# Heads stage: the order of VectorE's work within a slot

**Profile.** How to read it: one execution, slowest core, us unless ns; L and a number is a source line. 1 busy time by engine, 2 the same in 40 slices (tenths; PEclk the granted TensorE clock), 3 DMA queues, 4 the chain that set the end, 5 groups by cost and what they waited for, 6 DMA issues and landing times. The chain is left out here.

```text
span 469.5 us, 6424 instructions; the slowest of 8 cores (462.3 to 469.5 us)
## 1 busy us (share of the span) xinstructions
PE 413.4 (88%) x2214; PEld 318.8 (68%) x2216; DVE 365.0 (78%) x587; ACT 326.7 (70%) x514; POOL 209.4 (45%) x176
## 2 busy tenths in 40 slices
PE   6677899989989999999999999999999876794993
PEld 5435667767866787878787878878756665542772
DVE  6766978999758989999898989899756877826312
ACT  4477898999547888788787878788846841782321
POOL 4558889997016044434444434444407004442001
PEclk9767999999969999999999999999999995997898
DMA  5996200000000110110110011011000000000001
GB/s 102 286 195 132 59 2 0 1 0 1 2 0 0 24 23 24 23 24 23 24 23 10 14 25 22 24 23 25 1 1 1 1 0 2 0 1 1 0 0 24
DMA packets 13955, 13.43 MB, mean 29 GB/s; under 512 B 8482, under 2 KB 9698, under 8 KB 13922
## 3 DMA queue, kind: packets, MB, share of 16 engines
q1 hardware_dynamic: 11618, 6.72, 7.0%
q0 software_dynamic: 2304, 6.29, 5.9%
HBM read 14.82 MB, written 0.29 MB: 32 GB/s over the span
## 5 line engine op out<-in xcount | busy, mean ns | idle before, releaser
L1075 DVE TENSOR_TENSOR heads_PTl<-heads_T_ps,heads_PTh 128x512 fp32r<-128x512 f32 x128 | 83.8, 688 | 10.1 <-ACT heads_PTh L970 10.1
L1070 DVE CUSTOM_DVE_ANT_0 heads_neg<-layer_S_ps,program_mask 128x1024 f32<-128x1024 f32 x64 | 77.8, 1220 | 10.0 <-PE layer_S_ps L872 9.3
L970 ACT ACTIVATE heads_PTh<-heads_T_ps 128x512 fp32r<-128x512 f32 x128 | 69.2, 590 | 22.1 <-PE heads_T_ps L884 21.9
L979 ACT ACTIVATE heads_P<-heads_neg,heads_nmax 128x1024 f32<-128x1024 f32 x64 | 74.1, 1157 | 12.8 <-DVE heads_nmax L1070 10.4
L269 POOL TENSOR_TENSOR first_y<-first_y,first_e 128x1024 f32<-128x1024 f32 x31 | 73.6, 2397 | 6.4 <-ACT first_e L531 5.9
L872 PE MATMUL layer_S_ps<-heads_x_cols,heads_y_st 128*128 128x512 f32 x256 | 70.7, 399 | 3.3 <-DVE heads_y_st L1033 2.6
L884 PE MATMUL heads_T_ps<-program_ident,heads_P 128*128 128x128 f32 x512 | 68.4, 274 | 2.0 <-DVE heads_PTl L1075 1.9
L884 PEld LDWEIGHTS heads_T_ps<-program_ident,heads_P 128*128 128x128 f32 x512 | 59.4, 140 | 12.9 <-DVE heads_PTl L1075 4.9
L872 PEld LDWEIGHTS layer_S_ps<-heads_x_cols,heads_y_st 128*128 128x128 f32 x256 | 47.1, 188 | 18.5 <-DVE heads_y_st L1033 5.6
L895 PE MATMUL heads_O_ps<-heads_PTh,heads_x_rows 128*128 128x512 f32 x128 | 56.6, 442 | 0.0
L895 PE MATMUL heads_O_ps<-heads_PTl,heads_x_rows 128*128 128x512 f32 x128 | 50.6, 395 | 0.0
(11 more groups left out here) (382 smaller groups left out, 779.2 us busy)
## 6 DMA issues: line engine op xcount, KB each, us to landing
program_adjT<-in_adjT_dram POOLq DMA_DIRECT2D x8, 512.0 KB, 10.1
heads_rB<-row_dram SPq DMA_DIRECT2D x14, 256.0 KB, 3.9
program_mask<-in_adj_dram POOLq DMA_DIRECT2D x8, 256.0 KB, 19.7
program_wT<-in_WhT_dram SPq DMA_DIRECT2D x2, 256.0 KB
program_w_twice<-in_L_gnn_Wh_dram SPq DMA_DIRECT2D x2, 256.0 KB
program_x<-in_x_dram SPq DMA_DIRECT2D x1, 256.0 KB, 3.8
first_y<-in_HT_dram SPq DMA_DIRECT2D x1, 256.0 KB, 5.9
first_raw_h<-in_H_dram SPq DMA_DIRECT2D x1, 256.0 KB, 6.2
```

Source lines behind the costliest of these rows:

```text
L970: act.activation(PTh[n % 4][:, :], t_bank(t_item(n // 8, n % 8))[:, :], ACT.Copy).then_inc(pt_hi, 1)
L979: act.activation(P[c % 2][:, i % 4, :], neg[i % 2][:, :], ACT.Exp, bias=nmax[:, i % 2, :], scale=-1.0, accum_out=den[c % 2][:, i % 4:i % 4 ...
L1070: dve.tensor_tensor_reduce(neg[i % 2][:, :], S_ps[r % 2][:, :], k.mask[:, i, :], -1.0, 3.0e38, ALU.add, ALU.min, nmax[:, i % 2, :]).then_i ...
L1075: dve.tensor_tensor(PTl[n % 4][:, :], t_bank(t_item(n // 8, n % 8))[:, :], PTh[n % 4][:, :].bitcast(F32), ALU.subtract).then_inc(pt_lo, 1)
```

**Timings so far.**

| | before |
|---|---|
| time, median of 3 runs | 471.86 us (471.12 to 472.55) |
| profiled execution: time, span of its slowest core | 471.23 us, 469.5 us |
| spans of the eight cores | 462.3 to 469.5 us |
| busy share of the span: PE, DVE, ACT, POOL | 88%, 78%, 70%, 45% |
| busy from 280 to 305 us, of 25.00: PE, DVE, ACT, POOL | 24.36, 22.99, 20.39, 11.45 us |
| granted TensorE clock from 205 to 330 us | 1.00 of full speed |
| VectorE idle before the masked maxima (L1070), in all | 10.0 us, 9.3 of it until scores came |
| VectorE idle before the lo subtractions (L1075), in all | 10.1 us, until hi came |
| ScalarE's copy of half of `att` (L965) | 0.63 us for one |

**Task.**

```python
def gat_layer(x, graph, W, b):
    h = x @ W
    s = jnp.einsum('bnd,bmd->bnm', h, h) * graph
    s = jnp.where(s == 0.0, NEG_INF, s)
    a = jax.nn.softmax(s, axis=2)
    return jnp.einsum('bnm,bmd->bnd', a, h) + b
heads = jax.vmap(lambda W, b: gat_layer(flow_x, graph, W, b))(Wh, bh)
cat = jnp.moveaxis(heads, 0, 2).reshape(B, N, H * D)
x = jax.nn.leaky_relu(cat, negative_slope=0.01)
```

**Patch.** VectorE's order within a slot becomes lo of the first block, masked maximum, lo of the second block. The normalisation `att` still comes between the two lo's, now behind the maximum. Instructions, operands and waits are the same ones, and the orders of the other engines are untouched.

```diff
                 u, i = s // NT, s % NT
-                if s < SLOTS:
-                    r = item(u, i)
-                    wait(dve, exp_done, s - 1)
-                    dve.wait_ge(s_filled, r)
-
-                    dve.tensor_tensor_reduce(neg[i % 2][:, :], S_ps[r % 2][:, :], k.mask[:, i, :], -1.0, 3.0e38,
-                                             ALU.add, ALU.min, nmax[:, i % 2, :]).then_inc(s_taken, 1)
                 for n in (2 * s - 10, 2 * s - 9):
                     if 0 <= n < BLOCKS:
                         dve.wait_ge(pt_hi, n + 1)
                         dve.tensor_tensor(PTl[n % 4][:, :], t_bank(t_item(n // 8, n % 8))[:, :], PTh[n % 4][:, :].bitcast(F32),
                                           ALU.subtract).then_inc(pt_lo, 1)
-                        if s % 4 == 1 and n == 2 * s - 10:
+                    if n == 2 * s - 10:
+                        if s < SLOTS:
+                            r = item(u, i)
+                            wait(dve, exp_done, s - 1)
+                            dve.wait_ge(s_filled, r)
+                            dve.tensor_tensor_reduce(neg[i % 2][:, :], S_ps[r % 2][:, :], k.mask[:, i, :], -1.0, 3.0e38,
+                                                     ALU.add, ALU.min, nmax[:, i % 2, :]).then_inc(s_taken, 1)
+                        if s % 4 == 1 and 0 <= n < BLOCKS:
                             take((s - 9) // 4)
```

**Outcome.**

| | before | after |
|---|---|---|
| time, median (range) of 4 runs, side by side | 471.49 us (470.96 to 472.55) | 522.42 us (522.03 to 524.28) |
| profiled execution: span of its slowest core | 469.5 us | 520.8 us |
| busy share of the span: PE, DVE, ACT, POOL | 88%, 78%, 70%, 45% | 83%, 71%, 63%, 40% |
| busy from 280 to 305 us, of 25.00: PE, DVE, ACT | 24.36, 22.99, 20.39 us | 21.18, 19.03, 15.94 us |

The account below looks back on a forecast made before the run. The prediction took a one-slot loop through VectorE and ScalarE as the bound: 3.65 us plus some 0.3, about 3.95 against 3.03 before, over 58 steps 53 us, a few steps perhaps taking some off; 522 us forecast, range 506 to 538.

Parts of the forecast that it names:

- the four links in a row: Heads stage, per slot: maximum to exponential 1.25 us, exponential to hi 1.16, hi with handover 0.59, lo 0.60; taken as 3.65.
- ScalarE's Prelu and its copy of half of att: On ScalarE, 0.69 and 0.63 us, each in the loop once in four slots: some 0.3 us per slot.
- VectorE's other work: On VectorE, second lo, att, acc and reciprocal were to fit into its wait for hi, adding nothing to the slot.
- The slot of 3.95 us on average: Heads stage: a slot was to become about 3.95 us, against 3.03 between maxima before the change.
- The sum, 58 steps of 3.95 less 3.03: From slot 5 to slot 63 the loop holds; the longer slots were to add 53 us.
- TensorE would wait about a quarter of each slot: TensorE in the heads stage: idle about a quarter of each slot; more lost if its granted clock fell from 1.00.
- The way to the other side: Hi ahead of the exponential, loop not binding: earlier lo saves most of VectorE's 10.1 us idle, about 463 us; faster 0.02.

**Why the prediction was right, and where its terms were off.**

The cause: the new order closes a dependency loop of one slot through two engines. (Hi is ScalarE's rounded copy of a turned block, lo is VectorE's remainder of the same block.) The maximum stands behind the first lo, that lo needs its hi, ScalarE makes that hi behind the exponential of the slot before, and that exponential needs the maximum of the slot before. In the changed kernel each link starts when the one ahead is ready, and a plain slot takes 3.62 us (maximum at 302.20, the next at 305.82). Shown three ways: moving only ScalarE's exponential out of that path, with VectorE's new order kept, brought 522.4 us down to 488.4; a spare 0.62 us copy in the path made it 548.1; the same copy outside the path left it at 521.4.

Point by point:

- That the slot cannot be shorter than the four links in a row, forecast as 3.65 us in a plain slot: 3.62 measured. From maximum to exponential it is 1.25, from there to hi 1.15, to lo 0.61, and to the next maximum 0.61. The forecast had added the links up to 3.60 and put 0.05 on top for a second handover between the engines; both handovers were already in the links, and 0.02 was missing.
- That ScalarE's Prelu and its copy of half of att lie in the path once in four slots each, forecast as some 0.3 us per slot from row durations of 0.69 and 0.63. Shown for both, at other prices. The slot with the Prelu took 4.21 us, 0.59 more than a plain one. The copy falls into two slots of each head. In the one without a projection the slot took 4.28 us (maxima at 294.29 and 298.57), 0.66 more: the copy itself starts 1.27 behind the exponential where hi or Prelu starts 1.15 behind it, and hi follows 0.53 later. In the other it is hidden. That is 0.23 us per slot on average.

```profile
294.29 1.22 DVE L1075 CUSTOM_DVE_ANT_0 heads_neg<-layer_S_ps,program_mask 128x1024 f32<-128x1024 f32 x1
298.57 1.22 DVE L1075 CUSTOM_DVE_ANT_0 heads_neg<-layer_S_ps,program_mask 128x1024 f32<-128x1024 f32 x1
```
```profile
295.55 1.15 ACT L979 ACTIVATE heads_P<-heads_neg,heads_nmax 128x1024 f32<-128x1024 f32 x1 [1.41 <-DVE heads_nmax L1075]
296.82 0.63 ACT L965 ACTIVATE heads_att_below<-heads_att 64x512 f32<-64x512 f32 x1
297.35 1.06 ACT L970 ACTIVATE heads_PTh<-heads_T_ps 128x512 fp32r<-128x512 f32 x2
```

- That VectorE's other work (second lo, att, acc, reciprocal) fits into its wait for hi: it does in most slots, and not in the one with the next head's projection. There the projection's lo (1.23 us), which the forecast did not list, comes on top, and VectorE works without a gap until the first lo at 314.22. That slot took 4.80 us, by VectorE's own work and not by the loop. This step was wrong in one slot of eight, and costs 0.15 us per slot on average.
- The slot of 3.95 us on average: 3.99 measured, from four plain slots of a head at 3.62, two at 4.21, one at 4.28 and one at 4.80. That it came so near is luck in part: the 0.23 us of Prelu and copy fell short of the 0.3, and the uncounted 0.15 of the projection filled the gap.
- The sum, 58 steps of 3.95 less 3.03, so 53 us: it came out near the measured 51 by errors that cancel. The 3.03 was a mean over all 64 slots with the five short ones at the start; from the sixth maximum on, the kernel before needs 184.6 us for 58 steps (148.20 to 332.8), 3.18 each, and the changed kernel 231.6 (150.31 to 381.9), 3.99 each. That is 47 us. The step into the sixth slot, not counted, made some 3 more: its maximum came at 148.20 before and waited for the first lo until 150.31 after, from nearly the same start (141.8 and 140.9).
- That TensorE would wait about a quarter of each slot, and might lose its clock by it: from 205 to 380 us it idled 27.8 of 175 us, about a sixth, and its granted clock stayed 1.00 in every 25 us stretch, the higher of its two levels (2.4 GHz). That risk didn't come about.
- The way to the other side, hi running ahead of the exponential and lo saving VectorE's waits, did not occur: the idle time before lo rose from 10.1 to 68.2 us.

A second cost lay beneath the loop and was not foreseen. With the loop opened 488.4 us remained, 14 above the same ScalarE order under VectorE's old one (474.5). Nine of them come from one slot per head, in which the projection holds a score buffer, so that TensorE waits for the late maximum to free the other: with the old order in that slot alone the kernel took 479.1 us, with the old order in another slot 488.0. No run measures that cost in the changed kernel itself. There TensorE waits just as long for the maximum (10.0 us in all), but VectorE waits only 0.7 us for scores, so it seems to add little to the 51 us. The last 4.7 us are not explained, and 3 us are the cost of ScalarE's changed order itself.

The Trainium skill, Perfetto Trace Analysis, section Optimization Strategy, says to find the gaps of the engine that is being optimised and to trace the semaphore behind each of them to the instruction that updates it. That is the reading which works here, and it has to be done on both engines: VectorE's 68 us lead to ScalarE's hi, ScalarE's 82 us lead back to VectorE's maximum. The same page of the Trainium skill, section Identifying the Most-Contended Engine, takes VectorE's and ScalarE's occupancy as a measure of how near they are to their limit. By it they have room here (19.03 and 15.94 of 25 us busy), and the trace agrees, since a 0.62 us copy found room on ScalarE at no cost, but only off the path.

**What to carry to other kernels.**

Before an instruction is moved on one engine, take each pair of engines that feed each other in every step, and write down what a step then waits for, through program order as well as through data. If a path leads from an operation back to the same operation one step later, the sum of its links is a lower bound on the step, however idle the engines are. A path that spans two steps has twice the time of a step for its links; before the change it was such a path, since both hi's stood ahead of their slot's exponential and the maximum did not wait for its own slot's lo. An operation that frees a buffer deserves the same look in the step in which a buffer is missing, and the mean step that a forecast subtracts has to be taken from the steady part alone.

**What the runs showed of the hardware.**

A row's duration is paid in full when another engine waits for it, and mostly less when the same engine goes on. Hi alone took 0.584 us on average, and 0.61 lay between its start and lo's. Lo has a duration of 0.69, but the next VectorE instruction starts 0.60 to 0.61 after it; the spare copy had 0.62, and hi behind it started 0.52 later. The Trainium skill, Perfetto Trace Analysis, section Optimizing Scalar/DVE Operations, says that the profiled latency of such an instruction holds a write acknowledgement that overlaps with the next instruction; the trace agrees, with about 0.1 us of overlap for either engine, though no run shows what the overlapped part consists of. The projection's lo, on 64 of the 128 partitions, is an exception: it lasts 1.23 us, and VectorE's next instruction starts 1.26 after it (312.96 to 314.22), with the hi that it needs started at 313.09 and so done by then; why is open. A loop is therefore priced by start-to-start times within an engine, and by the duration and a handover of 0.03 to 0.04 us where it passes to another (the maximum's accumulator read ends at 303.41, the exponential starts at 303.45).
